# An attention stage with another order in its opening, its weight splits and its sums of squares

**Profile.** One profiled execution on the slowest core, in us unless ns is written; L12 is line 12 of the kernel. 1 busy time (PEld: TensorE's weight loads), 2 busy tenths in 40 slices (PEclk: granted clock), 3 DMA queues, 4 the chain that ended last, 5 costly groups with the idle time before them and its releaser, 6 DMA issues. The chain is left out here.

```text
span 2848.2 us, 40639 instructions
## 1 busy us (share of the span) xinstructions
PE 2691.7 (95%) x14711; PEld 2213.1 (78%) x14711; DVE 2160.8 (76%) x3809; ACT 1131.1 (40%) x1884; POOL 843.9 (30%) x824
## 2 busy tenths in 40 slices
PE   5999899999999999999999999999699999999985
PEld 4888788888888888888888888888566666666652
DVE  5888877877787777787888767776348788888875
ACT  3443233433433343343344333333135555555553
POOL 3111211211121121122112112111026666666665
PEclk9999999999999999999999999999799999999997
DMA  5553323323333343323333323422543333333310
GB/s 199 186 206 135 123 95 135 133 101 127 113 128 132 110 124 122 117 100 145 141 115 132 130 89 110 172 90 104 197 129 104 117 124 115 120 115 117 120 42 19
DMA packets 119014, 350.99 MB, mean 123 GB/s; under 512 B 15776, under 2 KB 18720, under 8 KB 110112
## 3 DMA queue, kind: packets, MB, share of 16 engines
q1 hardware_dynamic: 116480, 339.74, 34.5%
q0 software_dynamic: 2336, 8.65, 0.9%
HBM read 251.75 MB, written 96.61 MB: 122 GB/s over the span
## 5 line engine op out<-in xcount | busy, mean ns | idle before, releaser
L562 PE MATMUL bank<-attention_xT,attention_w_hi 128*128 128x512 f32 x3072 | 964.2, 395 | 27.5 <-POOL attention_w_lo L327 24.8
L562 PEld LDWEIGHTS bank<-attention_xT,attention_w_hi 128*128 128x128 f32 x3072 | 572.3, 190 | 143.1 <-issue 28.7
L415 POOL TENSOR_TENSOR attention_sq_sum<-attention_sq_sum,attention_sq 128x512 f32<-128x512 f32 x128 | 206.5, 1613 | 1353.8 <-ACT attention_sq L544 1353.8
L562 PE MATMUL bank<-attention_xT,attention_w_lo 128*128 128x512 f32 x1536 | 604.0, 393 | 0.0
L571 PE MATMUL bank<-attention_w_hi,attention_xT 128*128 128x256 f32 x2048 | 382.3, 287 | 11.5 <-DVE attention_vl L716 11.5
L1210 PE MATMUL bank<-finish_w_out_hi,finish_og 128*128 128x512 f32 x1024 | 356.1, 410 | 22.0 <-DMA finish_og<-gated_heads 17.0
L562 PEld LDWEIGHTS bank<-attention_xT,attention_w_lo 128*128 128x128 f32 x1536 | 290.8, 189 | 63.7
L571 PEld LDWEIGHTS bank<-attention_w_hi,attention_xT 128*128 128x128 f32 x2048 | 320.0, 193 | 11.7 <-DVE attention_vl L716 11.7
L838 DVE TENSOR_TENSOR attention_sf<-bank,attention_dcy 128x512 f32<-128x512 f32 (+1 forms) x256 | 147.7, 619 | 190.0 <-PE bank L646 190.0
L571 PE MATMUL bank<-attention_w_lo,attention_xT 128*128 128x256 f32 x1024 | 290.7, 284 | 0.0
L850 DVE TENSOR_TENSOR attention_sl<-attention_sf,attention_sh 128x384 fp32r<-128x384 f32 (+1 forms) x384 | 252.7, 712 | 0.0
(11 more groups left out here) (193 smaller groups left out, 5036.9 us busy)
## 6 DMA issues: line engine op xcount, KB each, us to landing
attention_xT<-normed_turned SPq DMA_DIRECT2D x62, 2048.0 KB, 8.5
gated_heads<-attention_og_out SPq DMA_DIRECT2D x64, 1024.0 KB, 7.6
finish_og<-gated_heads SPq DMA_DIRECT2D x128, 512.0 KB, 3.7
normed_turned<-shared SPq DMA_DIRECT2D x24, 512.0 KB, 6.7
shared<-in_w_head SPq DMA_DIRECT2D x16, 512.0 KB, 8.7
finish_x<-in_x SPq DMA_DIRECT2D x32, 256.0 KB, 4.2
out<-finish_x SPq DMA_DIRECT2D x32, 256.0 KB, 4.2
attention_x_in<-in_x SPq DMA_DIRECT2D x5, 1024.0 KB, 9.6
```

The source lines that it names most:

```text
L415: g.tensor_tensor(sq_sum[:, col_b], sq_sum[:, col_b], sq[:, :], ALU.add).then_inc(s_acc, 1)
L562: mm = pe.matmul(dst[:, :], part[a][w][:, k, col:col + P], xT[i][:, b, k, :], start=(k == 0 and s == 0), stop=(k == KD - 1 and s == 2))
```

**Starting point.**

- time, median of 3 runs: 2852.68 us (2850.33 to 2853.21)
- the profiled execution: time: 2849.93 us
- the profiled execution: span: 2848.2 us
- TensorE matmul busy: 2691.7 us (95%)
- VectorE busy: 2160.8 us (76%)
- ScalarE busy: 1131.1 us (40%)
- GpSimd busy: 843.9 us (30%)

**Computes.**

```python
x = x + attn(layernorm(x))
# attn, per head h, head width 128:
q, k, v = split(silu(x @ w_qkv.T))              # per head
out = (q @ k.T * exp(-s_h * (i - j)) * (i >= j)) @ v
# over all 16 heads together:
out = norm_w * out * rsqrt(mean(out * out) + 1e-6)
return (sigmoid(x @ w_gate.T) * out) @ w_out.T
```

**Modification.**

- The opening: the slopes are loaded first, and the raw part of head 1 ahead of the third batch. `sq_sum` is cleared at once instead of at the end of the opening. VectorE takes the low half of the first part from GpSimd, and the normalisation of batch 1 from ScalarE; the normalisation of batch 2 goes into slot 0. ScalarE's sigmoids of the first query and key come earlier in its order. TensorE's second half of the first values waits for the product (`s_vm`) and not for its low half (`s_vl`).
- The weights of the next pair: part "query and key of head 0" is split one to two slots earlier (last slot of batch 6), head 1 in the slot before the last, gates in the last, ahead of that slot's addition of squares and not behind it.
- The sums of squares: 4 columns of tokens of batch b-1 are summed in the first slot of batch b of the last pair, in free columns of bank 2; only those of the last batch are left for after the last slot.

```diff
@@ -186,6 +186,7 @@
         w_s = sb("w_s", [P, 2, 4])
 
         S_BANK, Q_BANK, K_BANK, G_BANK, V_BANK, O_BANK = bank[0:3], bank[3], bank[4], bank[5], bank[6], bank[7]
+        SUMS = bank[2][:, S - P:S - P + 2 * B * KT]
 
         s_xin = [sem(f"x_in{i}_landed") for i in range(3)]
         s_raw = [sem(f"raw{i}_landed") for i in range(4)]
@@ -264,14 +265,14 @@
                     sp.dma_start(dram.w[kind][:, t, :], w_out16[:, 0:w]).then_inc(s_wst, 16)
                     sp.dma_start(dram.scale[kind][t * P:(t + 1) * P, :], w_s[:, n % 2, 1:2]).then_inc(s_sst, 16)
 
+                sp.dma_start(slope_b[:, :], slope.to_broadcast([P, NH])).then_inc(s_slope, 16)
                 load_x(0)
                 load_raw(QK0_W, 0)
-                sp.dma_start(slope_b[:, :], slope.to_broadcast([P, NH])).then_inc(s_slope, 16)
                 load_x(1)
                 load_raw(V_W, 0)
+                load_raw(QK1_W, 0)
                 load_x(2)
                 load_raw(G_W, 0)
-                load_raw(QK1_W, 0)
                 sp.dma_start(nw[:, :], norm_w).then_inc(s_nw, 16)
                 sp.dma_start(uix[:, :], indices[0]).then_inc(s_ix, 16)
                 sp.dma_start(dix[:, :], indices[1]).then_inc(s_ix, 16)
@@ -383,23 +384,22 @@
                 g.memset(c.ones[:, :], 1.0).then_inc(s_pool, 1)
                 g.memset(ones16[:, :], 1.0).then_inc(s_pool, 1)
                 g.wait_ge(s_kc, 4)
+                g.memset(sq_sum[:, :], 0.0).then_inc(s_zero, 1)
                 norm(0)
-                weights_lo(QK0_W, 0)
                 norm(1)
                 weights_lo(V_W, 0)
                 norm(2)
+                weights_lo(QK1_W, 0)
                 weights_lo(G_W, 0)
-                weights_lo(QK1_W, 0)
-                for m in range(2):
-                    g.wait_ge(s_turned, KD * m + KD)
-                g.memset(sq_sum[:, :], 0.0).then_inc(s_zero, 1)
                 for n, v, p, b, j in slots():
+                    if b == B - 2 and j == 1 and p + 1 < NP:
+                        weights_lo(QK0_W, p + 1)
                     if refresh(p, b):
                         if j == 0:
                             weights_lo(V_W, p + 1)
+                            weights_lo(QK1_W, p + 1)
                         else:
-                            weights_lo(QK0_W, p + 1)
-                            weights_lo(QK1_W, p + 1)
+                            weights_lo(G_W, p + 1)
                     if n + 1 in PREPARED and PREPARED[n + 1] > 2:
                         norm(PREPARED[n + 1])
                     if n == NAMED - 6:
@@ -413,8 +413,6 @@
                     if n:
                         g.wait_ge(s_acc, n)
                     g.tensor_tensor(sq_sum[:, col_b], sq_sum[:, col_b], sq[:, :], ALU.add).then_inc(s_acc, 1)
-                    if refresh(p, b) and j == 1:
-                        weights_lo(G_W, p + 1)
                     if n in LOADED:
                         load_rows(LOADED[n])
 
@@ -492,15 +490,13 @@
                 weights_hi(V_W, 0)
                 for k in range(KD):
                     x_hi(0, k)
-                normed(1)
+                weights_hi(QK1_W, 0)
+                sig_query(0)
+                sig_key(0)
                 weights_hi(G_W, 0)
                 for k in range(KD):
                     x_hi(1, k)
-                sig_query(0)
-                sig_key(0)
-                normed(2)
                 sig_values(0)
-                weights_hi(QK1_W, 0)
                 for n, v, p, b, j in slots():
                     if n < LAST:
                         sig_values(n + 1)
@@ -509,23 +505,21 @@
                     for k, (a, e) in enumerate(CHUNKS):
                         act.wait_ge(s_sf, n * 3 + k + 1)
                         nc.scalar.copy(sh[:, a:e], sf[:, a:e]).then_inc(s_sh, 1)
-                    if n in PREPARED and PREPARED[n] > 2:
+                    if n in PREPARED:
                         normed(PREPARED[n])
                     if refresh(p, b) and j == 0:
 
                         act.wait_ge(s_v, n + 2)
                         weights_hi(V_W, p + 1)
-                    if refresh(p, b) and j == 1:
-
-                        act.wait_ge(s_k, n + 1)
-                        weights_hi(QK1_W, p + 1)
                     if n < LAST:
                         sig_query(n + 1)
                         sig_key(n + 1)
+                    if b == B - 2 and j == 1 and p + 1 < NP:
+
+                        weights_hi(QK0_W, p + 1)
                     if refresh(p, b) and j == 0:
 
-                        act.wait_ge(s_k, n + 1)
-                        weights_hi(QK0_W, p + 1)
+                        weights_hi(QK1_W, p + 1)
                     act.wait_ge(s_g, n + 1)
                     if n:
                         act.wait_ge(s_og, n)
@@ -605,6 +599,15 @@
                                           w_q[:, k * P:(k + 1) * P], c.ident_bf[:, :])
                     mm.then_inc(s_tr, 1)
 
+                def sum_squares(b):
+
+                    pe.wait_ge(s_acc, 2 * B * (NP - 1) + 2 * b + 2)
+                    pe.wait_ge(s_pool, 7)
+                    for n in range(b * KT, b * KT + KT):
+                        mm = pe.matmul(SUMS[:, 2 * n:2 * n + 2], sq_sum[:, n * P:(n + 1) * P], c.ones[:, 0:2],
+                                       start=True, stop=True, skip_group_check=True)
+                    mm.then_inc(s_sum, 1)
+
                 pe.wait_ge(s_pool, 5)
                 for t in range(KT):
                     pe.wait_ge(s_nm, t + 1)
@@ -621,7 +624,7 @@
                     turn_x(1, k)
                 wait_part(V_W, 0)
                 values(0, 0)
-                pe.wait_ge(s_vl, 1)
+                pe.wait_ge(s_vm, 1)
                 values(1, 0)
                 for n, v, p, b, j in slots():
                     i = v % 2
@@ -662,6 +665,9 @@
                     else:
                         pe.wait_ge(s_xl, KD * 2)
                     head_rows(G_BANK, G_W, j * P, i).then_inc(s_g, 1)
+                    if p == NP - 1 and j == 0 and b:
+                        pe.wait_ge(s_sf, 3 * n + 3)
+                        sum_squares(b - 1)
                     if n in PREPARED:
                         pe.wait_ge(s_sf, 3 * n + 3)
                         for k in range(3):
@@ -698,11 +704,7 @@
                                 pe.wait_ge(s_xt[1 - i], 16 * ((v + 1) // 2))
                         pe.wait_ge(s_vl, n + 2)
                         values(j, 1 - i)
-                pe.wait_ge(s_acc, LAST + 1)
-                for n in range(B * KT):
-                    mm = pe.matmul(bank[0][:, 2 * n:2 * n + 2], sq_sum[:, n * P:(n + 1) * P], c.ones[:, 0:2],
-                                   start=True, stop=True, skip_group_check=True)
-                mm.then_inc(s_sum, 1)
+                sum_squares(B - 1)
 
             @block.vector
             def _(v_):
@@ -813,13 +815,20 @@
                 v_.wait_ge(s_dist, 3)
                 v_.tensor_scalar(dist[:, :], dist[:, :], 0.0, None, ALU.max).then_inc(s_dist, 1)
                 stats_of(0)
+                v_.wait_ge(s_wh[QK0_W], 1)
+                v_.tensor_tensor(wl[QK0_W][:, :], raw[QK0_W], wh[QK0_W][:, :].bitcast(F32), ALU.subtract
+                                 ).then_inc(s_wl[QK0_W], 1)
+                stats_of(1)
                 decay(0)
-                stats_of(1)
                 for k in range(KD):
                     x_lo(0, k)
-                stats_of(2)
+                v_.wait_ge(s_nb, 2)
+                for t in range(KT):
+                    xx = x_buf[1][:, t, :]
+                    v_.tensor_scalar(xx, xx, rs[:, 1, t:t + 1], nb[:, 1, t:t + 1], ALU.mult, ALU.add).then_inc(s_nm, 1)
                 queries(0)
                 keys(0)
+                stats_of(2)
                 for k in range(KD):
                     x_lo(1, k)
                 values(0, 0, 0)
@@ -894,8 +903,8 @@
                         decay(p + 1)
 
                 st = Steps(s_fin)
-                v_.wait_ge(s_sum, 1)
-                st.did(v_.tensor_copy(sm[:, 0, :], bank[0][:, 0:2 * B * KT].rearrange("p (n c) -> p n c", c=2)[:, :, 0]))
+                v_.wait_ge(s_sum, B)
+                st.did(v_.tensor_copy(sm[:, 0, :], SUMS.rearrange("p (n c) -> p n c", c=2)[:, :, 0]))
                 st.wait(v_)
                 rsqrt(v_, st, c.rs_out[:, :], sm[:, 0, :], sm[:, 1, :], sm[:, 2, :], float(NH * P), RMS_EPS)
                 st.wait(v_)
```

**Forecast.** TensorE was taken to bound the attention stage, so time is won only where it stands still. Ends of pairs 25, opening 7.5 and end 6 us were summed to 38 us, giving 2815 us, range 2805 to 2830.

**After the run.** The edit saved 1.2% of the run time.

The changed kernel takes 2817.48 us (median of 4 runs, 2814.39 to 2818.27) against 2851.51 us beside it: a ratio of 0.9882, 95% interval 0.9869 to 0.9894, 34.0 us less. The profiled executions have spans of 2848.2 and 2815.2 us, 33.0 us apart.

What follows compares the result with a forecast made beforehand.

Steps and rivals of the forecast that it cites:

- 25 us at the ends of pairs: Ends of pairs: earlier splits remove TensorE's 24.8 us of waits for low halves and some slow pace; 25 us net.
- 7.5 us in the opening: Opening: TensorE's second half of the first values waits for the product, and ScalarE's 2.92 us normalisation leaves the chain; 7.5 us.
- 6 us at the end of the stage: End of attention stage: of 64 matmuls taking 13.81 us, eight stay (1.7 us) and 56 go into slots; net 6 us.
- GpSimd, ScalarE and VectorE have slack for what moves: Whole change: these three engines can take the moved work, the total of their work being nearly the same.
- the next limit at the first end of a pair: First end of a pair: VectorE begins the decayed scores only at 300.03, so TensorE then waits for those; less is won.
- 4.9 us between the two: Opening: the product TensorE will wait for ends at 43.54, its work started at 48.49; 4.9 us between.
- half of 0.216 us each: The 56 moved matmuls are not free in TensorE-bound slots: estimated at half of 0.216 us each, 6 us.
- The way to a slower kernel: Splits ahead of the addition of squares delay ScalarE's square and TensorE's output product; about 2873 us; slower given 0.03.

**Why the prediction was right or wrong.**

The total was right: 2815 us was forecast, 2817.48 measured. It was the sum of three gains: 25 us at the ends of pairs, 7.5 us in the opening, 6 us at the end of the stage. The traces give 15.0, 12.6 and 6.3. The first was 10 us too large and the second 5 us too small; that the errors had opposite signs is luck.

**The main cause.** The 34 us come from three places of the attention stage where TensorE stood still or ran slowly: 20.8 us are idle time taken away, in the opening and at the ends of pairs, and 13.1 us are the same matmuls in less time, nearly half of that the sums of squares. Each part of the change alone, put on the kernel before, shows its share. With the earlier splits of the next pair's weights alone the kernel took 14.4 us less, with the new opening alone 12.2 us less, with the sums of squares per batch alone 5.0 us less: 31.6 us together. Between the two traces the same three give 15.0, 12.6 and 12.6 - 6.3 = 6.3 us.

**Ends of pairs: the mechanism was right, the term (25 us) too large.** The 24.8 us of waits for low halves did go, and less slow pace behind them was worth 4.5 us: between first and last scores TensorE was granted its low level of 1.2 GHz for 20.5 us before and 10.2 after. But the step "GpSimd, ScalarE and VectorE have slack for what moves" failed. VectorE had time enough on average (busy 76% of the span), not in that place: a subtraction of two operands in SBUF all but stands still while GpSimd subtracts a weight part (2.4 us). The key's subtraction took 2.77 us instead of 0.69 beside one low half, the scores' three subtractions 3.8 us instead of 1.62 beside one and 6.0 beside two. TensorE's output product waits for the scores' subtraction (in pair 1 that ends at 523.72 and the product starts at 523.81), so its idle time rose from 2.2 to 15.1 us, 12.8 of it in slots before the last of a pair. In the three pairs where the second low half came after the scores' subtraction, that slot stayed at 14.9 us. That this is the cause, and not ScalarE's copies, two runs show. With head 1's low half one slot later the slots before the last shrank (17.25 to 16.15 us in pair 1), and with head 0's moved as well, behind the addition of squares, they were those of the kernel before (15.19) while ScalarE's copies stayed put; the kernel took 2809.1 us. The prediction had seen that VectorE would be the next limit at the first end of a pair, and had counted nothing for the others.

The Trainium skill, page "SBUF — State Buffer", section "Who interferes with whom", states that VectorE's instructions with two SBUF inputs contend with GpSimd instructions that read SBUF, while those with at most one SBUF input outside the two-port modes do not. The traces agree: 2.77 us against 0.69 for two operands in SBUF, and 0.42, 0.28 and 0.69 us, as in undisturbed slots, for a product with one operand in a bank beside the same work of GpSimd.

**Opening: the term (7.5 us) too small.** It counted only the wait for the second half of the first values, and that went from 11.46 to 3.74 us, 7.7 us, as forecast. Two things were left out. The slopes are loaded first, so VectorE starts its statistics at 7.59 and not 9.70 us, and the first transposes begin 2.57 us earlier (15.02 against 17.59); with the slopes put back to third place 2.16 us of that were lost again (17.18). And TensorE ran less long at its slow pace: the first query and key took 6.95 us from their start to the next transposes instead of 8.37, the second half of the values 4.41 instead of 5.29, 2.3 us together. 7.7 + 2.6 + 2.3 = 12.6. Only 7.7 + 2.6 = 10.3 us are the same in every run with this opening; how much of the 2.3 us belongs to the change stays open. The slow pace varies between executions: with the new opening alone the first query and key took 8.42 us, as long as before, and the second half of the values 4.22, so that the first scores came 11.3 us earlier and not 12.6.

Before, TensorE waited there for the low half of the values, now for the product that the low half is taken from. The prediction counted 4.9 us between the two without asking what filled them. The trace before shows it: the conversion between product and low half took 4.14 us beside GpSimd's clearing of `sq_sum`, where it takes 0.43 undisturbed.

```profile
43.57 4.14 DVE L714 CAST attention_vh<-attention_sig_v 128x512 fp32r<-128x512 f32 x1
...
43.92 3.51 POOL L395 MEMSET attention_sq_sum<- 128x4096 f32 x1
```

So clearing early would by itself have taken away some 3.7 of the 4.9 us (an estimate, 4.14 - 0.43); the change does both, and no run tells them apart.

**End: right.** The 64 matmuls of 13.81 us became 8 of 1.20 us at the end, and 56 inside 7 slots that grew by 0.9 us each, 6.3 us; the prediction had 6 us for them, at half of 0.216 us each. The 13.81 us ran at a granted clock of 0.50, its low level of 1.2 GHz; those inside the slots at 1.00. That TensorE has no room in such a slot is shown by the run with these sums alone: 5.0 us less (2.3 to 7.7), not 12.6.

**The way to a slower kernel** that was named, splits ahead of the addition of squares that hold up ScalarE's square and so the output product, was not seen: it put 8.4 us on each end of a pair. The output product did become the wait, but through VectorE's subtraction: in pair 1 GpSimd finished head 0's low half at 508.15 and then stood idle 3.25 us until ScalarE's square let the addition start, so that low half did not hold the addition up.

**What to carry to other kernels.**

When a wait for one engine's work is moved away, look at which instructions of the other engines that work will now run beside: GpSimd's subtraction of a weight part cost VectorE about 2.1 us each time it met a subtraction with both operands in SBUF (2.77 against 0.69 us, 3.83 against 1.62), and nothing beside a product with one operand in a bank. Where a tiny load is waited for by the engine that opens the chain, issue it first; here that was worth 2.2 us. Work moved off the end into slots that the bounding engine fills is paid there again; what is won is only the pace (0.10 us a matmul in a slot against 0.22 at the end, where TensorE had just stood still).

**What was not expected of the hardware.**

The pace of TensorE in the opening is not the same in every execution of the same code. In three kernels with the same opening and the same 3.74 us wait (the changed one, head 1's low half moved, both moved), the granted clock from 36 to 42 us was 0.72, 0.54 and 0.72, and the first scores came at 41.19, 43.01 and 41.15 us. The kernel with 0.54 (head 1's low half moved), busy time of TensorE by stretch (stretch, length, busy and matmuls, granted clock, share and GB/s of the transfers):

```profile
36.00:42.00 6.00, 4.28 (x20) 0.54 0.76 306
42.00:48.00 6.00, 6.00 (x31) 0.89 0.95 326
```

The same stretches of the changed kernel:

```profile
36.00:42.00 6.00, 5.22 (x28) 0.72 0.96 350
42.00:48.00 6.00, 6.00 (x32) 1.00 0.87 345
```

In the first the second half of the values began at the low level (1.2 GHz: 0.21 us a matmul of 256 columns), in the other at full clock (2.4 GHz: 0.12 us) and fell to the low level 1 us later. That is 0.88 us (5.29 against 4.41). The other 0.94 us arose before the wait: matmuls of 512 columns started 0.43 us apart until 24.0 us in the changed kernel and until 26.1 in the other, and 0.23 us from there on, so the first query and key took 6.95 and 7.89 us. So 1.8 us of such an opening are the luck of one execution, and differences of that size between single traces show nothing.

A clearing by GpSimd seems to hold VectorE's conversions up as well. Beside it one took 4.14 us instead of 0.43 in the kernel before; moved to the start, the 3.52 us memset stretched two conversions of VectorE from 0.36 and 0.48 us to 3.81 and 3.94 us:

```profile
3.06 3.81 DVE L811 CAST ident_bf<-ident 128x128 bf16<-128x128 f32 x1 [3.06 <-POOL ident L380]
3.20 3.94 DVE L812 CAST attention_dist<-attention_dist 128x512 f32<-128x512 int32 x1
...
3.28 3.52 POOL L387 MEMSET attention_sq_sum<- 128x4096 f32 x1
```

VectorE scales the slopes right behind them, at 7.06 us and without an idle row, so in the changed kernel the clearing and no longer the load may set that start; an opening without it there was not tried.
